# A gather ring of 13 slots instead of 8, with at most four gathers under way

### What is the reference?

```python
om = conv3x3(x, w_off) + b_off                    # 18 offsets and 9 masks for each pixel
pos = clip(base + tap + offset, 0, H + 1)         # one position per pixel and tap
v1, v2, v3, v4 = px[y1, x1], px[y1, x1 + 1], px[y1 + 1, x1], px[y1 + 1, x1 + 1]
value = hh * hw * v1 + hh * lw * v2 + lh * hw * v3 + lh * lw * v4
value = value * sigmoid(mask)
out = einsum('nhwkc,ock->nohw', value, w)         # 9 taps x 256 channels to 256 channels
```

### Which lines change?

The ring has 13 slots instead of 8. Before each gather from the fifth on, GpSimd also waits until the gather four places ahead has landed. The wait for a free slot stays.

```diff
-    SLOTS = 8
+    SLOTS = 13
+    UNDER_WAY = 4
...
                     if s >= SLOTS:
 
                         pool.wait_ge(value_ready, s - SLOTS + 1)
+                    if s >= UNDER_WAY:
+
+                        landed = s - UNDER_WAY
+                        pool.wait_ge(gathered[landed % SLOTS], 16 * (landed // SLOTS + 1))
                     pool.indirect_dma_start(out=ring[:, s % SLOTS, :], out_offset=None, in_=quads,
                                             in_offset=bass.IndirectOffsetOnAxis(ap=idx[:, s:s + 1].bitcast(U32), axis=0)
                                             ).then_inc(gathered[s % SLOTS], 16)
```

### What does the profiler show before the change?

The page is one execution under the profiler, slowest core; times in us unless marked ns, Lnnn a source line. Parts: engine busy times, 40 slices in busy tenths (PEclk is TensorE's granted clock), DMA queues, the critical chain, the costliest instruction groups (busy, mean ns, idle before and its releaser), DMA issues. The chain is left out here.

```text
span 982.5 us, 13644 instructions; the slowest of 8 cores (954.5 to 982.5 us)
## 1 busy us (share of the span) xinstructions
PE 840.0 (85%) x4608; PEld 478.7 (49%) x4608; DVE 707.8 (72%) x1717; ACT 436.6 (44%) x963; POOL 386.2 (39%) x393
## 2 busy tenths in 40 slices
PE   0789889789787887888778799899999996899996
PEld 0534344334333333333333344444666665499994
DVE  6386876776988889786777477534677876785776
ACT  1443433334443444443434476433467673673113
POOL 2355554445555655555553200497222222500000
PEclk9989899899989999999989899999999997799999
DMA  9499997989999999999996200000000000473752
GB/s 283 144 333 324 283 306 246 290 277 284 334 304 303 309 333 330 334 310 311 316 293 258 70 0 1 1 0 1 0 1 1 1 1 18 113 190 93 203 158 86
DMA packets 58005, 182.84 MB, mean 186 GB/s; under 512 B 6128, under 2 KB 13904, under 8 KB 57808
## 3 DMA queue, kind: packets, MB, share of 16 engines
q0 software_dynamic: 41472, 151.01, 47.5%
q1 hardware_dynamic: 16464, 30.95, 10.7%
HBM read 175.84 MB, written 6.11 MB: 185 GB/s over the span
## 5 line engine op out<-in xcount | busy, mean ns | idle before, releaser
L373 POOL DMA_INDIRECT d_ring<-in_table,d_idx x288 | 271.8, 944 | 253.1 <-DVE d_val L632 135.5
L632 DVE SCALAR_TENSOR_TENSOR d_partial<-d_ring,d_wt,d_partial 128x256 f32<-128x256 f32 x576 | 238.9, 483 | 110.0 <-ACT d_partial L425 92.4
L732 PE MATMUL d_acc<-d_val_c,d_w 128*128 128x512 f32 x576 | 288.9, 626 | 2.3 <-issue 2.3
L425 ACT ACTIVATE d_partial<-d_ring,d_wt 128x256 f32<-128x256 f32 x288 | 131.8, 477 | 143.7 <-DMA d_ring<-in_table,d_idx 111.1
L715 PE MATMUL d_tp<-g_ident,d_val 128*128 128x128 f32 x576 | 113.1, 301 | 77.1 <-DVE d_val L632 39.6
L715 PEld LDWEIGHTS d_tp<-g_ident,d_val 128*128 128x128 f32 x576 | 64.6, 146 | 194.0 <-DVE d_val L632 99.7
L732 PEld LDWEIGHTS d_acc<-d_val_c,d_w 128*128 128x128 f32 x576 | 103.4, 200 | 92.2 <-issue 91.3
L418 ACT ACTIVATE d_val_c<-d_tp 128x512 f32<-128x512 f32 x144 | 77.9, 592 | 140.7 <-PE d_tp L715 87.3
L632 DVE SCALAR_TENSOR_TENSOR d_val<-d_ring,d_wt,d_partial 128x256 f32<-128x256 f32 x288 | 124.6, 474 | 0.0
L892 POOL TENSOR_TENSOR a_keys<-a_keys,a_qs 128x512 f32<-128x512 f32 x32 | 33.3, 1042 | 100.5 <-DVE a_qs L990 100.5
L1087 PE MATMUL a_proj<-e_w_keys,a_xn 128*128 128x512 f32 x128 | 62.9, 615 | 0.4
(11 more groups left out here) (217 smaller groups left out, 982.7 us busy)
## 6 DMA issues: line engine op xcount, KB each, us to landing
i_win<-patch SPq DMA_DIRECT2D x12, 896.0 KB, 5.9
d_ring<-in_table,d_idx POOLq DMA_INDIRECT x288
patch<-i_kern SPq DMA_DIRECT2D x8, 448.0 KB, 4.2
g_x<-patch SPq DMA_DIRECT2D x4, 896.0 KB, 5.9
g_x<-in_x SPq DMA_DIRECT2D x3, 1024.0 KB, 9.4
d_w<-in_w_dcn SPq DMA_DIRECT2D x1, 2304.0 KB, 21.2
out<-g_x SPq DMA_DIRECT2D x8, 256.0 KB, 2.1
g_x<-in_x SPq DMA_DIRECT2D x2, 512.0 KB, 14.2
```

The source lines that it names most:

```text
L373: pool.indirect_dma_start(out=ring[:, s % SLOTS, :], out_offset=None, in_=quads, in_offset=bass.IndirectOffsetOnAxis(ap=idx[:, s:s + 1].bi ...
L425: nc.scalar.activation(partial_of(s), ring[:, s % SLOTS, 0:C], ACT.Copy, scale=wt[:, 0, s:s + 1]).then_inc(first_ready, 1)
L632: nc.vector.scalar_tensor_tensor(dst, ring[:, s % SLOTS, corner * C:(corner + 1) * C], wt[:, corner, s:s + 1], partial_of(s), ALU.mult, AL ...
L732: mm = nc.tensor.matmul(acc_of(i, o), w[:, h, k, o * P:(o + 1) * P], val_c[:, tap % 2, h, :], start=(k == 0 and h == 0), stop=(k == KK - 1 ...
```

### What were the times without the change?

| what | value |
|---|---|
| time, median of 3 runs | 1045.68 us (986.09 to 1067.18) |
| profiled execution, its own time | 984.66 us |
| span of its slowest core (core 7) | 982.5 us |
| spans of cores 0 to 6 | 954.5 to 966.8 us |
| busy on core 7: TensorE, VectorE, ScalarE, GpSimd | 85%, 72%, 44%, 39% |
| first gather issued, first use of one, last gather issued (core 7) | 36.0, 40.2, 532.2 us |
| start of the last VectorE step of the stage, core 7 | 540.7 us |
| the same, cores 0 to 6 | 515.9 to 528.9 us |
| VectorE, one of its three operations of a step | 0.474 to 0.483 us |

### What did the forecast say?

The prediction took DMA traffic to bound the sampling stage: 481 us of work in 499 us, so about 18 us lost to consumer stalls. Getting most back gave 984.7 - 18 = about 967 us, range 950 to 1030.

### Did it help?

New time over old: 1.0315, so slower.

| | before | changed |
|---|---|---|
| median of 4 runs, us | 1015.88 (985.17 to 1067.18) | 1021.80 (1016.56 to 1078.06) |
| profiled execution, its own time, us | 984.66 | 1016.56 |
| span of the slowest core (core 7 in both), us | 982.5 | 1014.8 |
| start of the last VectorE step of the stage, core 7, us | 540.7 | 575.5 |
| from there to the end, core 7, us | 441.8 | 439.3 |

The ratio is 1.0315, 95% interval 1.0271 to 1.0359: slower. In some executions, of the kernel before too, the cores of one die (0 to 3, or 4 to 7) show a lower granted clock, as 0.81 to 0.82 against 0.95 to 0.97 in the changed kernel's 1078.06 us; ratios and means leave those out, and the kernel with 13 slots and no cap, whose six executions all had it on cores 0 to 3, is read on cores 4 to 7 alone.

A forecast was written before the change was run, and what follows sets the result against it.

The forecast's parts named there:

- some 18 us: Sampling stage, slowest core: DMA engines have 499 us for 481 us of work, so about 18 us are lost to consumer stalls.
- What bounds the stage: Sampling stage: DMA traffic bounds it, 467 us of gather packets plus some 14 us of weights, 1.62 us a gather.
- The cap itself should cost nothing: Gather issue: when the oldest of four lands, three remain, 4.9 us of transfer, against 0.94 us to issue and 4.2 us to first use.
- The way to the other side: Sampling stage: loaded gathers land 8 us after issue, four give one per 2.0 us, 80 us more, 1060 us; slower, chance 0.12.
- Most of the 18 us come back: Sampling stage: thirteen slots let GpSimd go on through stalls of 5 to 8 us, keeping DMA busy; 984.7 to about 967 us.

### Why was the prediction wrong?

**The main cause.** The prediction was 967 us, from 984.7 us less some 18 us; the profiled execution took 1016.56 us. The kernel became slower, 1.0315 times, because four gathers under way don't keep the DMA engines busy here. With the cap a gather took 6.4 us (median, core 0) from its issue to its landing, and GpSimd began the next issue 0.76 us behind that landing: four gathers in some 7.3 us, one per 1.825 us, where the kernel before had one per 1.659 us. Over 287 periods that is 48 us on core 0, whose span grew from 959.2 to 1009.8 us. On the slowest core, which had lost time before, the stage ended 34.8 us later. The cap with the old ring of 8 slots took 1.050 times the time before; with a cap of six and 13 slots the time was that of before (981.0 against 981.7 us); with a cap of three it was 1105.04 us. So it is the number under way, and neither the longer ring nor the waiting as such. That 1016.56 us lies within the stated range of 950 to 1030 us is luck: its upper end was put there for the spread of the times before, and not for a cost of the cap.

**What bounds the stage: right.** The prediction said that the DMA traffic bounds it, at about 1.6 us a gather. With 13 slots and no cap the period was 1.602 us at a DMA share of 1.00, with ten gathers under way on average; nothing that was tried on the issue side went much lower (1.595 us on core 6 of the same kernel).

**"The cap itself should cost nothing": wrong, and the step that decided.** The cap alone, with the ring of 8 as it was, cost 5.0%. The step compared what is left to move when the oldest of four lands, three gathers or 4.9 us, with the 0.94 us of an issue and the 4.2 us from the first issue to its first use, which was that of an idle queue. It left out two things. One is the gap from the landing to the next issue, 0.76 us, which by itself takes up the margin of 0.7 us between 4.9 and 4.2. The other is that the landing is that of the slowest of 16 parts: by the landing records of core 0 the last part of a gather came 1.8 us (median) behind its first after the change, and 3.3 us before. The engines that are ahead have by then used up part of the 4.9 us, and the first part of the next gather lands 4.5 us (median) behind its issue. That some of the 16 engines run dry in between is seen in the packet records of core 0. From the landing to 2.75 us behind the next issue 14.5 packets were in progress on average, and from 3.25 to 4 us behind it, shortly before the first part of that gather lands, 15.5; before the change the same stretches around an issue had 15.7 and 15.8. With a cap of three they had 11.9 and 14.6 (core 4). The DMA share of core 0 fell from 0.99 to 0.93 in the same window. Which engines stood idle the records don't say.

The safe way was to count. Before the change the trace had a median landing of 8.6 us on core 0 and a gather every 1.659 us, so 5.2 were under way on average. A cap below the average that the kernel uses by itself must bind. Binding alone isn't the loss: a cap of six was also what ended last before nearly every gather, at a DMA share of 0.99.

The Trainium skill, "DMA: Bandwidth & Descriptors", section "Anatomy of one DMA — SWDGE (gpsimd) path", fits a transfer that GpSimd issues as 2.0 us plus its bytes divided by 436e3 per us. For the 524,288 bytes of a gather that is an estimate of 3.2 us by that page of the Trainium skill, and with the gap of 0.76 us four under way would give one per 1.0 us, quicker than the DMA traffic allows: by that the cap would have cost nothing. The quickest landing on core 0 after the change took 3.9 us and the median 6.4 us, with eight cores gathering at once, and the measurement decides. On the parts, the Trainium skill, in the same page's section "Why a DMA increments its semaphore by 16 and not by 1", says that each engine posts its own increment when its data have landed, and that only the full 16 mean all of it. The trace agrees: core 0 has 16 landing records for nearly every gather, 1.8 us apart from first to last.

**The way to the other side: the right mechanism, too large.** The prediction named that a loaded gather may land only after 8 us, so that four give one per 2.0 us, and put 1060 us to it. A landing of 8.6 us went with five under way on average; with four it fell to 6.4 us, with three to 5.5 us. The latency comes down with the queue, so the loss was some 32 us (984.66 to 1016.56) and not 80. This way had been given the small chance, 0.12, though the landing of 8.6 us stood in the trace before.

**"Most of the 18 us come back" with 13 slots: wrong in size.** The mechanism is there: in a stall of 5.17 us of TensorE GpSimd waited 2.60 us before a gather, where it had waited 5.51 us in one of 3.99 us. But under the cap of four the extra slots were hardly used: on five of the eight cores a ring of 8 would have had a free slot at every issue. And 18 us was the idle DMA time of one core in one execution, core 7, 16 us above the next. With 13 slots and no cap cores 4 to 7 ended at medians of 953.4 to 954.9 us, against 959.2 to 965.4 us before: 4 to 12 us. (The other cores can't be compared.) With a cap of six the slowest core gained nothing that could be told. A gain read from the slowest core of one trace holds only if that core is slow for the same reason each time.

### What carries over to other kernels?

Before limiting how many transfers are under way, count them: the time from issue to landing under load, divided by the period (the time from one issue to the next), is the number that the kernel uses, and a cap below it is a new limit. The period under a cap is (landing + the gap to the next issue) / cap, here (6.49 + 0.81) / 4 = 1.825 us. A DMA share of 0.99 at 5 under way doesn't say that 4 would do. Take the landing time from the trace at the load of the stage, and expect it to shrink as the queue gets shorter, so that the loss is less than the old landing time would give: 8.6 us stood in the trace before, 6.4 us came.

### What did the runs show of the hardware?

A gather of 128 rows of 4 KB, issued by GpSimd with all eight cores at work, landed after a median of 5.5 us with three under way, 6.4 us with four, 9.0 us with at most six and 16.4 us with ten on average. From three to four it grows by 0.9 us and the period falls from 2.120 to 1.825 us; from six to ten it grows by 7.4 us, and the period only falls from 1.666 to 1.602 us. GpSimd's next issue began 0.76 us behind the landing it had waited for. The more gathers are under way, the further a gather's 16 parts drift apart: from the first to the last to land it took 1.3 us with three (median, core 4), 1.8 us with four (core 0), 3.3 us with five on average (core 0, before the change), 3.6 us with at most six (core 4) and 9.6 us with ten on average (core 7).
